# Per-tile cross-attention for the last batch, mask by matmul, half the division on ScalarE, a third token place

**Profile.** The page is one execution under the profiler, slowest core; times in us unless marked ns, Lnnn a source line. Parts: engine busy times, 40 slices in busy tenths (PEclk is TensorE's granted clock), DMA queues, the critical chain, the costliest instruction groups (busy, mean ns, idle before and its releaser), DMA issues. The chain is left out here.

```text
span 392.1 us, 7508 instructions
## 1 busy us (share of the span) xinstructions
PE 356.0 (91%) x2526; PEld 301.6 (77%) x2526; DVE 286.3 (73%) x848; ACT 191.7 (49%) x350; POOL 149.3 (38%) x162
## 2 busy tenths in 40 slices
PE   8989989879999999989999999999999759776794
PEld 7668879757887889879888889789779547735783
DVE  2999996566788769865878768679846865895513
ACT  1659663145358463645675324665972221392130
POOL 5797867726533344542215343441221510000001
PEclk9999999999999999999999999999999955999888
DMA  8981648665324347362125344531321123000000
GB/s 284 351 289 65 236 155 236 139 189 123 95 90 123 98 132 223 91 168 80 56 83 132 86 144 136 155 105 57 110 82 49 46 71 80 16 2 15 0 29 27
DMA packets 29798, 45.55 MB, mean 116 GB/s; under 512 B 3648, under 2 KB 20544, under 8 KB 29760
## 3 DMA queue, kind: packets, MB, share of 16 engines
q1 hardware_dynamic: 24336, 40.08, 33.4%
q10 hardware_dynamic: 5424, 4.98, 4.9%
HBM read 26.31 MB, written 5.24 MB: 80 GB/s over the span
## 5 line engine op out<-in xcount | busy, mean ns | idle before, releaser
L1450 POOL TENSOR_TENSOR a_lo<-a_flat,a_hi 128x512 fp32r<-128x512 f32 x32 | 42.1, 1316 | 46.2 <-ACT a_flat L877 46.1
L620 PE MATMUL acc<-wo_s,a_hi 128*128 128x256 f32 x256 | 49.5, 293 | 0.9 <-POOL a_lo L1450 0.8
L1255 DVE CUSTOM_DVE_ANT_0 q_int<-bank,mask_s 128x256 bf16<-128x256 f32 x128 | 45.1, 417 | 6.7 <-PE bank L700 6.7
L1439 POOL TENSOR_TENSOR q_T<-q_T,rope_s 128x512 f32<-128x512 f32 x24 | 30.7, 1280 | 48.7 <-DMA rope_s<-rope_t 46.8
L588 PEld LDWEIGHTS bank<-v_s,p_near 128*128 128x128 f32 x256 | 36.5, 191 | 11.1 <-issue 9.3
L588 PE MATMUL bank<-v_s,p_near 128*128 128x129 f32 x256 | 43.1, 277 | 1.5 <-POOL p_far L1457 1.5
L620 PEld LDWEIGHTS acc<-wo_s,a_hi 128*128 128x128 f32 x256 | 39.4, 189 | 4.9 <-POOL a_lo L1450 2.3
L1474 POOL TENSOR_TENSOR small<-small,half 128x2 f32<-128x2 f32 (+1 forms) x16 | 10.9, 681 | 80.6 <-DVE small L1145 80.6
L515 PE MATMUL bank<-x_hi,wqkv_hi 128*128 128x256 f32 x124 | 39.0, 315 | 0.0
L565 PE MATMUL bank<-q_T,k_T 128*128 128x512 f32 x64 | 32.9, 600 | 4.7 <-POOL q_T L1439 4.7
L877 ACT CAST a_hi<-bank 128x512 fp32r<-128x512 f32 x32 | 18.6, 581 | 35.4 <-PE bank L602 24.6
(11 more groups left out here) (167 smaller groups left out, 931.6 us busy)
## 6 DMA issues: line engine op xcount, KB each, us to landing
wo_s<-wo_parts SPq DMA_DIRECT2D x24, 512.0 KB, 3.3
rope_s<-rope_t SPq DMA_DIRECT2D x54, 128.0 KB, 2.4
wo_parts<-wo_s SPq DMA_DIRECT2D x8, 512.0 KB, 3.3
xs<-in_wo SPq DMA_DIRECT2D x8, 256.0 KB, 5.8
kS<-xo_T ACTq DMA_DIRECT2D x16, 128.0 KB, 2.8
qS<-xo_T ACTq DMA_DIRECT2D x16, 128.0 KB, 2.7
stage<-in_wqkv SPq DMA_DIRECT2D x2, 512.0 KB, 5.3
xp_T<-in_wqkv SPq DMA_DIRECT2D x2, 512.0 KB, 7.1
```

Of the source, the lines that this page charges most:

```text
L620: ins = mm(acc[:, t, :], a[x], wo_s[:, slot, w, m, :], start=(j == 0 and t == 0 and m == 0 and p == 0), stop=(j == PAIRS - 1 and m == 1 an ...
L1255: v.tensor_tensor_reduce(out=q_int[:, m, :], in0=bank("xscore", b, j, 0, t)[:, m * T:(m + 1) * T], in1=mask_s[:, t, :], scale=-1.0, scalar ...
L1439: g.tensor_tensor(dst, dst, (rope_s if b else rope_t)[:, n % 2], ALU.add).then_inc(sig["rotated", 0], 1)
L1450: g.tensor_tensor(a_lo[:, j % 2], a_flat[:, j % 2], a_hi[:, j % 2].bitcast(F32), ALU.subtract)\
```

**Old kernel.**

| quantity | value |
|---|---|
| median of 3 runs | 395.19 us (393.12 to 397.87) |
| the profiled execution's own time | 393.86 us |
| span in its profile | 392.1 us |
| TensorE (PE) busy | 356.0 us, 91% |
| VectorE (DVE) busy | 286.3 us, 73% |
| ScalarE (ACT) busy | 191.7 us, 49% |
| GpSimd (POOL) busy | 149.3 us, 38% |
| granted TensorE clock from 320 to 330 us | 0.50 of full |

**Reference program.**

```python
# self-attention, per head; then x = layernorm(x + out @ Wo)
logits = 30 * tanh(q @ k.T * SCALE / 30);  causal;  out = softmax(logits) @ v
# cross-attention
q = w8a8_linear(x, wq, bq)                      # per-token scale, rounded to integers
scores = q @ k.T * inv_sqrt_d + mask
o = softmax(scores) @ v
x = layernorm(x + w8a8_linear(o, wo, bo))
# feed-forward
keep = top_4_of_16(softmax(x @ Wr.T + br))
x = layernorm(x + (gelu(x @ W1.T) * keep) @ W2.T)
```

**Patch.**

- A third place for tokens: batches use the places in turn, and the buffer of the closing norm is the third. The closing norm is done in place. The tokens of batch 2 are loaded early, those of batch 3 some plan steps after batch 0's output has been stored.
- The last batch's cross-attention is made once per token tile: stream `x` holds tile 0, a new stream `y` holds tile 1. Signals of that part are kept per tile.
- In the transposed scores of the last batch the mask is added by TensorE: the mask is split into a rounded part and a rest, and both are multiplied by an identity into the same PSUM bank. ScalarE then takes the exponential out of PSUM.
- In self-attention's division, VectorE still takes the reciprocals. For the first token tile the multiplication goes to ScalarE, two instructions of 128 columns; the second stays on VectorE.
- `ORDER` is another string.

```diff
+TOKENS, STORE_STEPS = 3, 8
+def group(b, t):
+    return [t] if b == B - 1 else list(range(TT))
+def span(b, t):
+    return slice(t * P, (t + 1) * P) if b == B - 1 else slice(0, T)
...
-    "romnmxsxxxmnnxxmxmxnsxxmmmxxxmxrnxxxmmmxsxxxmsxmnmoxxmmxxxnmxmmmmmoxmmmxmxcxxnxnccnxxxnxxonxxxxxnxnxxxxxx"
-    "xxxxxxxxxxxoonxxxnnnnnonononnnonnnnonono")
+    "sxmsrmxmxxmmmxsnmxnxxmxxsmsmxmsxxmommxxmmxxmmxmxxmxxxnoxxmmxxmmxnxoxmmmxmcxyncxyxcxynxynyxxxxnyyyxxxnxyxx"
+    "nyxyyxyxynyoxxyyxyxyyyxyyoxxyxyxyxyxxyyxynxxyxyynxyonnnonnnoooonnnonnnnonn")
...
             "x": [op for b in every for op in cross_ops(b)],
+            "y": cross_ops(B - 1, 1),
...
-        z = [y1[:, n] for n in range(2)]
+        tokens = [(y1[:, 0], y1[:, 1], third)[b % TOKENS] for b in range(B)]
+        mask_hi, mask_lo = x_hi, x_lo
+        ident_r = wq_hi[:, 0, 0:P]
...
+            def xprob_last(b, j, t):
...
+                ps = claim("xprob", b, j, t)[:].rearrange("p (k m n) -> p k m n", k=TT, m=2)
+                for k in range(TT):
+                    mm(ps[:, k], kS[0:XSHIFT, j, k * P:(k + 1) * P], qS[0:XSHIFT, j, :, span(b, t)],
+                       start=True, stop=False)
+                    for part in (mask_hi, mask_lo):
+                        ins = mm(ps[:, k], ident_r, part[:, k, span(b, t)].unsqueeze(1).to_broadcast([P, 2, P]),
+                                 start=False, stop=part is mask_lo)
+                ins.then_inc(filled, 1)
...
+            def divide(b, i):
...
+                for m in range(2):
+                    c0 = m * (HD + 1)
+                    ins = activation(a_s[:, j % 2, 0, m, :], ps[:, c0:c0 + HD], ACT.Copy, scale=a_rec[:, 0, m:m + 1])
+                ins.then_inc(sig["attn_first", 0], 1)
...
+            def xprob_last(b, j, t):
...
+                activation(xe[j // 2 % 2][:, j % 2, :, :, span(b, t)],
+                           bank("xprob", b, j, t)[:].rearrange("p (k m n) -> p k m n", k=TT, m=2), ACT.Exp)\
+                    .then_inc(sig["xexp", t], 1)
...
                 v.reciprocal(rec, ps[:, :, HD:HD + 1]).then_inc(sig["attn_rec", 0], 1)
+                if t == 0:
+                    return
...
-                do(v.tensor_tensor(y3[:, t, :], bank("ffn", b, 0, t)[:, 0:C], z[b % 2][:, t, :], ALU.add))
-                layer_norm(2, [t], do, done, y3)
+                y = tokens[b]
+                do(v.tensor_tensor(y[:, t, :], bank("ffn", b, 0, t)[:, 0:C], y[:, t, :], ALU.add))
+                layer_norm(2, [t], do, done, y)
```

More of the change, by code:

```diff
@@ L102, in cross_ops @@
         ops += [("xscore", j) for j in range(4 * half, 4 * half + 4)] + [("turn_n", half), ("send_n", half)]
+    if b == B - 1 and t == 0:
+        ops.append(("split_m", 0))
     for g in range(QUADS):
@@ L107, in cross_ops @@
     ops.append(("xmix", QUADS - 1))
-    ops = [(kind, b, i, 0) for kind, i in ops] + [("turn_o", b, 0, t) for t in range(TT)]
-    return ops + [(kind, b, 0, 0) for kind in ("quant_o", "turn_ox", "outproj", "scale2")]
+    ops = [(kind, b, i, t) for kind, i in ops] + [("turn_o", b, 0, n) for n in group(b, t)]
+    return ops + [(kind, b, 0, t) for kind in ("quant_o", "turn_ox", "outproj", "scale2")]
 def network_ops(b):
@@ L183, in build_decoder @@
     for kind, b, i, t in plan:
-        for k in range(BANKS.get(kind, 0)):
+        for k in range(banks_of(kind, b)):
             where[kind, b, i, t, k] = n_uses
@@ L266, in build_decoder @@
         w1_f = xp_T[:].rearrange("p j k m q -> p (j k m q)").rearrange("p (c n) -> p c n", c=CK)
-        maskT_s, y3 = (flat[:, (HT + CK * n) * T:(HT + CK * (n + 1)) * T].rearrange("p (t c) -> p t c", t=TT)
-                       for n in range(2))
-        z = [y1[:, n] for n in range(2)]
+        maskT_s, third = (flat[:, (HT + CK * n) * T:(HT + CK * (n + 1)) * T].rearrange("p (t c) -> p t c", t=TT)
+                          for n in range(2))
+        tokens = [(y1[:, 0], y1[:, 1], third)[b % TOKENS] for b in range(B)]
+        mask_hi, mask_lo = x_hi, x_lo
+        ident_r = wq_hi[:, 0, 0:P]
         spare = xp_T[:].rearrange("p j k m q -> p (j k m q)").rearrange("p (s c n) -> p s c n", s=PIECES - PLAIN, c=CK)
@@ L337, in released @@
             kind, b, i, t, k = key
+            last = b == B - 1
             table = {
@@ L350, in released @@
             name, n = table[kind]
-            return sig[name, t if name in PER_TILE else 0], count(name, b, n)
+            g = t if name in PER_TILE or (last and name in PER_GROUP) else 0
+            return sig[name, g], count(name, b, n, g)
         block = ctx.enter_context(nc.Block())
@@ L360, in load_tokens @@
                     sp.wait_ge(quant_w, 14)
-                for t in range(TT):
-                    wait_for(sp, "ln3", b - 2, 0, t)
-                sp.dma_start(y1[:, b % 2], rows(x[b])).then_inc(xtok_in[b % 2], 16)
+                if b == 2:
+                    for n in range(PLAIN):
+                        sp.wait_ge(piece_lo[n], 2)
+                if b >= TOKENS:
+                    for t in range(TT):
+                        sp.wait_ge(sig["stored", t], 16 * (b - TOKENS + 1))
+                sp.dma_start(tokens[b], rows(x[b])).then_inc(xtok_in[b], 16)
             def load_wo(b, j):
@@ L456, in _ @@
             sp.dma_start(br_s[:], br.partition_broadcast(P)).then_inc(route_in, 16)
-            for kind, b, i, t in plan:
+            reload = plan.index(("scale3", 0, 0, TT - 1)) + STORE_STEPS
+            for n, (kind, b, i, t) in enumerate(plan):
+                if n == reload:
+                    load_tokens(TOKENS)
                 if kind == "rot" and b:
@@ L483, in _ @@
                 elif kind == "send_q":
-                    send_q(b)
+                    send_q(b, t)
                 elif kind == "send_n":
-                    send_n(b, i)
+                    send_n(b, i, t)
                 elif kind == "xprob" and i == XPAIRS - 1 and b + 1 < B:
                     load_masks(b + 1)
-                elif kind == "norm3" and t == TT - 1 and b + 2 < B:
-                    load_tokens(b + 2)
                 elif kind == "scale3":
                     wait_for(sp, "ln3", b, 4, t)
-                    sp.dma_start(out[b, t * P:(t + 1) * P, :], y3[:, t, :]).then_inc(sig["stored", t], 16)
+                    sp.dma_start(out[b, t * P:(t + 1) * P, :], tokens[b][:, t, :]).then_inc(sig["stored", t], 16)
             for t in range(TT):
@@ L598, in turn @@
                     pe.wait_ge(ident_in, 16)
-                wait_for(pe, "attn", b, 2 * j + 1)
+                wait_for(pe, "attn_first", b, j)
+                wait_for(pe, "attn", b, j)
                 for m in range(2):
@@ L702, in xscore, with turn_n @@
                     ins.then_inc(filled, 1)
[L704 to L708, removed]
+            def turn_n(b, half, g):
+                ps = claim("turn_n", b, half, g)
+                wait_for(pe, "xmax", b, 8 * len(group(b, g)) * (half + 1) - 1, g)
+                for t in group(b, g):
                     ins = transpose(ps[0:XPAIRS, t * P:(t + 1) * P], xneg[:, t, half * XPAIRS:(half + 1) * XPAIRS], ident_s[:])
@@ L742, in turn_z @@
                 ps = claim("turn_z", b)
-                wait_for(pe, "ln2", b, 9)
+                if b < B - 1:
+                    wait_for(pe, "ln2", b, 9)
+                else:
+                    for t in range(TT):
+                        wait_for(pe, "ln2", b, 5, t)
                 for c in range(CK):
                     for t in range(TT):
-                        ins = transpose(ps[:, c * T + t * P:c * T + (t + 1) * P], z[b % 2][:, t, c * P:(c + 1) * P], ident_s[:])
+                        ins = transpose(ps[:, c * T + t * P:c * T + (t + 1) * P], tokens[b][:, t, c * P:(c + 1) * P], ident_s[:])
                 ins.then_inc(filled, 1)
@@ L831, in _ @@
                 elif kind == "turn_x":
-                    turn_ints(kind, b, "quant_y")
+                    turn_ints(kind, b, t, "quant_y")
                 elif kind == "query":
-                    int_product(kind, b, "y_T", 0)
+                    int_product(kind, b, t, "y_T", 0)
                 elif kind == "turn_q":
-                    turn_q(b)
+                    turn_q(b, t)
                 elif kind == "xscore":
-                    xscore(b, i)
+                    xscore(b, i, t)
                 elif kind == "turn_n":
-                    turn_n(b, i)
+                    turn_n(b, i, t)
+                elif kind == "xprob" and b < B - 1:
+                    xprob(b, i)
                 elif kind == "xprob":
-                    xprob(b, i)
+                    xprob_last(b, i, t)
                 elif kind == "xmix":
-                    xmix(b, i)
+                    xmix(b, i, t)
                 elif kind == "turn_o":
@@ L964, in turn_q, with turn_n, turn_ints, split_mask @@
                 act.wait_ge(k_in, 96 * (b + 1))
-                wait_filled(act, "turn_q", b)
+                wait_filled(act, "turn_q", b, 0, t)
```

(130 more changed lines are left out.)

219 lines of the change are left out of this document (111 added, 108 removed).

**Effect.** New time over old: 0.9726, so faster.

The changed kernel took 383.75 us (median of 4 runs, 383.4 to 385.29) against 394.25 us for the kernel before (median of 4: the three runs of the table and one more): ratio 0.9726, 95% interval 0.9654 to 0.9798. The profiled execution took 383.44 us, its span is 381.7 us.

The account below looks back on a forecast made before the run. The prediction took TensorE to bound the middle and a serial 54 us chain the end; minus 6.5, 3 and 2 us, plus 2.5 us for mask matmuls, made minus 9 us: 386 us, from 377 to 395 us.

Parts of the forecast that it names:

- minus 9 us in the tail: Last batch, quantising to transpose of normed tokens, a 54 us serial string: interleaving two token tiles saves 9 us net.
- TensorE is full ahead of the tail, so nothing is to be had there: Middle stretch: TensorE, busy for all 50 us, is the bound, so relief of VectorE there gives almost nothing.
- almost nothing: Self-attention in the middle stretch: gain expected from halving VectorE's 27.2 us of divisions by moving work to ScalarE.
- the way to the other side: TensorE bounds the last stretch with 7.7 us more, ScalarE's divisions delay the middle: about 400 us; slower by over 1%: 0.09.
- quantising to first scores: Start of the last batch's cross-attention, after 313.31 us: quantising and projecting one tile first saves about 2 us.
- probabilities: Last batch, 342.96 to 356.05 us, 13.1 us: first tile's part hides under the second's scores, minus 6.5 us.
- closing steps: Last batch, 356.05 to 367.26 us, 11.2 us: half width for the tile that ends last, minus 3 us.
- The price of the mask matmuls: Last batch: 64 mask matmuls add 7.7 us to TensorE, 2.5 us surfacing as batch 2's feed-forward work needs it.

**Why the prediction was right in its time and wrong in its reasons.**

The forecast was 386 us, faster, and 383.75 us came. The sum behind it, minus 9 us in the tail and nothing ahead of it, is not what happened: about 3 us came from the quantising of the last batch to the end (2.0 us up to the transpose of its normed tokens, 1.1 us behind it), and 7.3 us ahead of it. That the time came out near the forecast is luck: 7.3 us that the sum did not have took the place of about 7 us of the tail that did not come.

**The main cause is the new order of the operations ahead of the last batch's first norm.** Both lists hold the same 388 operations up to there. With the new order of these and no other part of the change, the kernel before went from 395.1 to 388.7 us. With the old order put back for them the changed kernel took 397.9 us, 14 us more; about 6 us of that is the order itself (with the division on VectorE in both it is 391.9 against 385.9 us), the rest is the moved division, which harms by 6.0 us under the old order and helps by 2.2 us under the new.

- **The step that failed: TensorE is full ahead of the tail, so nothing is to be had there.** It was read off one stretch, 100 to 150 us, where TensorE was busy for all 50 us. One stretch earlier, from 50 to 100 us, it was busy for 42.5 us in the kernel before, and 49.4 us after. The new order was a part of the change that the sum had no term for. Ahead of the tail TensorE waited in the kernel before for scores' inputs (4.7 us for GpSimd's rotary additions, which waited up to 6.9 us for a DMA) and for the division (2.6 us), most of it in that stretch; after, 0.6 and 0.7 us are left. Which of the moved operations does it was not isolated: with the new order for the first 122 operations alone the kernel gained 0.6% of the order's 1.6%, and part of what was won was lost again, with a 2.9 us wait where the old order took over.
- **The division on ScalarE: "almost nothing" was right for the new order only.** Taken out of the changed kernel it left 385.9 us, 2.2 us more. Put alone into the kernel before it made that slower, 399.4 against 393.8 us. ScalarE then stood 4.48 us before a division that waited for VectorE's reciprocal, with a tanh behind it whose scores were ready, and TensorE waited 4.0 us, against 0.3 us, for attention outputs that pass through ScalarE behind such waits. In the changed kernel ScalarE waited nearly as long for reciprocals (25.5 against 29.4 us in the first 305 us) without that. That ScalarE with divisions added could hold up the middle was named as the way to the other side; the new order is what kept it from happening.
- **The tail: minus 9 us was the term that was mis-sized; about 2 us came.** From quantising to the transpose it was 54.0 us before and 52.0 us after. With the last batch's cross-attention for both tiles at once again, and the front as changed, the kernel took 386.8 us, 3.0 us more, of which its trace puts 1.8 us in this part (53.8 us) and 1.2 us ahead of it, where the operations are the same. Behind the transpose it took 23.8 us, as in the changed kernel (23.7 us), so the 1.1 us there are not the split's. By steps the forecast was near at the start alone; the first scores of the kernel before stand in its chain at

```profile
327.84 2.05 PE bank L700 x8
```

| step of the last batch | before, us | after, us | forecast |
|---|---|---|---|
| quantising to first scores (313.31 to 327.84; 306.02 to 318.36) | 14.5 | 12.3 | -2 |
| scores (to 342.96; to 331.53) | 15.1 | 13.2 | not counted |
| probabilities (to 356.05; to 347.43) | 13.1 | 15.9 | -6.5, and +2.5 for mask matmuls |
| closing steps (to 367.26; to 357.98) | 11.2 | 10.6 | -3 |

- **The granted clock is a rival for the first two steps that no run took out.** TensorE had half clock (0.50 of full, 1.2 GHz) for about 17 us at the start of the tail in the kernel before and for about 10 us in the changed one; it fell in an idle stretch of 5.75 us before, and behind idle stretches of 1.58 and 1.89 us after. Over the step up to the first scores the mean was 0.54 before and 0.69 after, over the scores 0.88 and 0.90; in the other two it was 1.00 in both. In the chain the first eight score matmuls and the twelve feed-forward matmuls behind them took 2.05 and 2.25 us before, 1.81 and 1.84 us after. So up to 0.7 us of the 1.9 us of the scores can be the clock, and the 2.2 us ahead of them are not shown to come from the split.
- **Nothing of the first tile's probabilities hid under the second tile's scores.** The order puts all of them behind the last score of the second tile: the chain goes from the last score matmul at 331.29 us straight to the first probability matmul at 331.53 us. From there TensorE is full, 20 of 20 us from 330 to 350 us, with 32 probability and 64 mask matmuls at about 0.12 us each, 11.3 us, and VectorE waits 12.45 us for the end of it. VectorE's timeline in the changed kernel (idle time in brackets):

```profile
348.05 0.26 DVE L1400 RECIPROCAL xrec<-bank 128x16 f32<-128x16 f32 x1 [12.45 <-PE bank L796]
348.34 0.42 DVE L1402 TENSOR_TENSOR q_tmp<-bank,xrec 128x256 f32<-128x256 f32 x1
348.68 0.25 DVE L1400 RECIPROCAL xrec<-bank 128x16 f32<-128x16 f32 x1
348.97 0.42 DVE L1402 TENSOR_TENSOR q_tmp<-bank,xrec 128x256 f32<-128x256 f32 x1
```

- **The closing steps do not run at half width, for the same reason.** The rows above are the two tiles, one right behind the other: they end together, so every closing step is done twice, and 0.6 us was saved where 3 us were forecast.
- **The price of the mask matmuls, 7.7 us of which 2.5 us surface:** without them, with the mask added by VectorE again, the kernel took 385.8 us, 2.0 us more and not less. The difference is no larger than that between two executions of the same front, so no cost and no gain is shown. The feed-forward matmuls of the batch before, given as the reason for the price, do not run in that part in either kernel; the additions that come back to VectorE fill what TensorE gives up.

How firm the small terms are: the order's share stands clear of the scatter, and so does the harm of the division under the old order. The 2.2 us of the division under the new order and the 2 to 3 us of the tail are the size of the 2.3 us by which the start of quantising moved between executions with the same operations ahead of it. That the third token place has a share of its own was not tried alone; with it and the tail per tile, under the old order and with the division on VectorE, the kernel took 391.9 against 393.8 us.

**What to carry to other kernels.**

Where every engine follows one static list of operations, the order of the list is a part of the kernel with a price: look at every stretch of the span for idle time of the busiest engine, not at one full stretch or at the mean, before writing that nothing is to be had. Work moved to an engine with time to spare (ScalarE was busy 49%) can still cost time, when it waits in that engine's order ahead of work that another engine needs soon; how long it waits says little (25.5 us cost nothing where 29.4 us went with a loss of 5.6 us). Move it together with its place in the list. A split in two tiles hides something only if the order lets one tile run ahead of the other: check which step of the second tile stands beside which of the first.

**What the runs showed of the hardware.**

Three executions, of kernels with the same operations in the first 306 us, reached the same point at 306.0, 307.2 and 308.3 us, with TensorE busy 49.4, 47.8 and 46.8 us from 50 to 100 us. So one trace of this kernel places an early point to about 2 us, and a difference of that size between two traces wants timed runs behind it.
